# A single key stack in 64-row TensorE tiles, and a causal mask added on VectorE

### What is the reference?

```python
# per core: x (512, 256), ctx (64, 256); 16 heads of 16
def perceiver(x, ctx):                       # layer 0
    q, k, v = heads(x @ Wq + bq), heads(ctx @ Wk + bk), heads(ctx @ Wv + bv)
    x = x + softmax(q @ k.T / 4) @ v @ Wo + bo
    return x + gelu(x @ W1 + b1) @ W2 + b2
def decoder(x, ctx):                         # layer 1
    h = layernorm(x)
    q, k, v = rope(heads(h @ sa_wq + ..) / 4), rope(heads(h @ sa_wk + ..)), heads(h @ sa_wv + ..)
    s = where(tril, q @ k.T, -inf)           # 512 x 512 per head, causal
    x = x + softmax(s) @ v @ sa_wo + ..
    x = x + cross_attention(layernorm(x), ctx)
    return x + gelu(layernorm(x) @ fc1_w + ..) @ fc2_w + ..
```

### Which lines change?

The two key stacks become one that holds both heads' keys without zeros; each score and peak product then contracts over 64 rows and names its half of the array, `(64 * (j % 2), 0)`. The banks are laid out anew so that the products of one bank share a half. The mask matmuls go; the maxima come from one fused VectorE instruction for each head and token tile, which adds a float32 mask to the scores in place and reduces them. The clearing of the key stacks goes, and a key tile is copied in one instruction over 128 partitions. Exponentials and GpSimd selects cover the columns that a bank holds. The scheduler's model of hops, its durations, `MOVED` and `LEAN` are replaced, so the order of all steps is computed anew; these tables, about 150 lines, are left out here, as are the lines of the scheduler.

```diff
@@ -48,15 +48,13 @@
 
 
 SCORE_BANKS = [
-    [[(0, 0, 0, 256), (1, 0, 256, 256)], [(2, 0, 0, 256), (3, 0, 256, 256)],
-     [(j, 1, 128 * j, 128) for j in range(4)]],
-    [[(2 * m, k, 0, 256), (2 * m + 1, k, 256, 256)] for k in range(3) for m in range(2)]
-    + [[(j, 3, 128 * j, 128) for j in range(4)]],
+    [[(p, k, 0, 256 - 128 * k), (p + 2, k, 256 - 128 * k, 256 - 128 * k)] for k in range(2) for p in range(2)],
+    [[(p, k, 0, 256 if k < 3 else 128), (p + 2, k, 256 if k < 3 else 128, 256 if k < 3 else 128)]
+     for k in range(4) for p in range(2)],
 ]
 
 PEAK_BANKS = [
-    [[(0, 1, 0, 256), (1, 1, 256, 256)], [(2, 1, 0, 256), (3, 1, 256, 256)],
-     [(j, 0, 128 * j, 128) for j in range(4)]],
+    [[(p, i, 0, 128 * (i + 1)), (p + 2, i, 128 * (i + 1), 128 * (i + 1))] for i in (1, 0) for p in range(2)],
     [[(j, i, 0, 384 + 128 * i)] for i in range(2) for j in range(4)],
 ]
 
...
@@ -606,11 +678,11 @@
             ctx_cos, ctx_sin = sb("ctx_cos", [P, 8], c=c), sb("ctx_sin", [P, 2, 8], c=c)
             key_raw = {l: sb(f"key_raw{l}", [P, D], c=c) for l in CROSS_LAYERS}
             key_sin = sb("key_sin", [P, D], c=c)
-            behind = sb("behind", [P, P], c=c)
             kctx = {0: sb("kctx0", [P, PAIRS, 2 * S], F32R, c)}
             vctx = {0: sb("vctx0", [P, PAIRS, VW], c=c)}
 
-        kstack = [sb(f"kstack{p}", [P, PAIRS, T], F32R) for p in range(2)]
+        kstack = sb("kstack", [P, PAIRS, T], F32R)
+        sb("spare", [P, PAIRS, T])
 
 
         W["wq1"], W["wo1"] = hi_lo("wq1", [P, KT, D]), hi_lo("wo1", [P, KT, D])
@@ -624,7 +696,7 @@
 
         ident, cols = sb("ident", [P, P]), sb("cols", [P, N_COLS])
         rope_cos, rope_sin = sb("rope_cos", [P, NT, 8]), sb("rope_sin", [P, NT, 2, 8])
-        ident_bf, mask = sb("ident_bf", [P, P], BF16), sb("mask", [P, 4, P], BF16)
+        behind = sb("behind", [P, T])
         rows_bc = sb("rows_bc", [P, len(ROWS), D])
         pick = sb("pick", [P, H, S], F32R)
         minus_half = sb("minus_half", [P, TPH])
...
@@ -678,8 +750,15 @@
                     most[semaphore.name] = semaphore, value
             return most.values()
 
-        def kflip_ends(h, t, g):
-            return [end_of(e, ("kflip", 1, h, t, g)) for e, _ in parts_of(("kflip", 1, h, t, g))[1:]]
+        def head_rows(j):
+
+            return slice(HR * (j % 2), HR * (j % 2 + 1))
+
+        def ends_under_kstack():
+
+            ends = [end_of("dve", ("rows", 0, h, i)) for h in range(HALVES) for i in range(TPH)]
+            ends += [end_of("dve", ("cflip", 2)), end_of("act", ("cflip", 2)), end_of("dve", ("cvals", 2))]
+            return latest(*ends)
 
         def readers_before(pool, step):
 
@@ -961,22 +1040,17 @@
                 elif kind == "peak":
                     _, h, g, b = step
                     queries = [last_end(("qflip", 1, h, t, g // 2)) for t in range(TPH)]
-                    keys = [end for hh in range(h + 1) for t in range(TPH) for end in kflip_ends(hh, t, g // 2)]
+                    keys = [last_end(("kflip", 1, hh, t, g // 2)) for hh in range(h + 1) for t in range(TPH)]
                     for end in latest(*queries, *keys):
                         pe.wait_ge(*end)
-                    pe.wait_ge(*end_of("dve", ("mask",)))
                     for read in readers_before("bank", step):
                         pe.wait_ge(*read)
                     out = bank_of(step)
                     entries = PEAK_BANKS[h][b]
                     for n, (j, i, at, n_keys) in enumerate(entries):
                         t = 2 * g + j // 2
-                        mm(out[:, at:at + n_keys], qstack[h][:, t, i * P:(i + 1) * P],
-                           kstack[j % 2][:, t, 0:n_keys], n == 0, False)
-
-                    n, width = len(entries), entries[0][3]
-                    last = mm(out[:, 0:n * width].rearrange("p (a k) -> p a k", a=n)[:, :, width - P:],
-                              ident_bf[:], mask[:, 0:n, :], False, True)
+                        last = mm(out[:, at:at + n_keys], qstack[h][head_rows(j), t, i * P:(i + 1) * P],
+                                  kstack[head_rows(j), t, 0:n_keys], n == 0, n == len(entries) - 1, (HR * (j % 2), 0))
                 elif kind == "shift":
                     _, l, h, g = step
                     n = 4 if l == 1 else H
@@ -1015,8 +1089,9 @@
                     entries = SCORE_BANKS[h][b]
                     for n, (j, k, at, n_q) in enumerate(entries):
                         t = 2 * g + j // 2
-                        last = mm(out[:, at:at + n_q], kstack[j % 2][:, t, k * P:(k + 1) * P],
-                                  qstack[h][:, t, TH - n_q:TH], n == 0, n == len(entries) - 1)
+                        last = mm(out[:, at:at + n_q], kstack[head_rows(j), t, k * P:(k + 1) * P],
+                                  qstack[h][head_rows(j), t, TH - n_q:TH], n == 0, n == len(entries) - 1,
+                                  (HR * (j % 2), 0))
                 elif kind == "weigh":
                     _, h, g, k = step
                     acc = bank_of(("weigh", h, g, 0))
@@ -1163,11 +1238,10 @@
                 elif kind == "kflip":
                     _, _, h, t, g = step
                     n = tokens_of(h, t)
-                    for p in range(2) if last_engine(step) == "act" else range(1):
-                        act.wait_ge(*end_of("pool", ("clear_keys", p)))
-                        rows_ = slice(HR * p, HR * (p + 1))
-                        last = nc.scalar.activation(kstack[p][rows_, 4 * g:4 * g + 4, n * P:(n + 1) * P],
-                                                    src[rows_, :].rearrange("p (a n) -> p a n", a=4), ACT.Copy)
+                    for end in ends_under_kstack():
+                        act.wait_ge(*end)
+                    last = nc.scalar.activation(kstack[:, 4 * g:4 * g + 4, n * P:(n + 1) * P],
+                                                src[:].rearrange("p (a n) -> p a n", a=4), ACT.Copy)
                 elif kind == "shift":
                     _, l, h, g = step
                     n = 4 if l == 1 else H
@@ -1182,7 +1256,8 @@
                     for read in readers_before("probs", step):
                         act.wait_ge(*read)
                     u = unit("probs", step)
-                    last = nc.scalar.activation(probs[u][:], src[:], ACT.Exp, scale=SCALE)
+                    width = sum(columns_of(step)) if kind != "cscore" else 512
+                    last = nc.scalar.activation(probs[u][:, 0:width], src[:, 0:width], ACT.Exp, scale=SCALE)
                 elif kind == "cweigh":
                     _, l, h, w = step
                     if w == 0:
...
@@ -1440,10 +1509,11 @@
                 elif kind == "peak":
                     _, h, g, b = step
                     entries = PEAK_BANKS[h][b]
-                    n, width, i, j = len(entries), entries[0][3], entries[0][1], 4 * g + entries[0][0]
-                    last = nc.vector.tensor_reduce(neg_max[h][:, i, j:j + n],
-                                                   src[:, 0:n * width].rearrange("p (a k) -> p a k", a=n), AX.X, ALU.max,
-                                                   negate=True)
+                    dve.wait_ge(const_loaded["behind"], 16)
+                    for j, i, at, n_keys in entries:
+                        scores = src[:, at:at + n_keys]
+                        last = nc.vector.tensor_tensor_reduce(scores, scores, behind[:, T - n_keys:], -1.0, 3e38,
+                                                              ALU.add, ALU.min, neg_max[h][:, i, 4 * g + j:4 * g + j + 1])
                 elif kind == "tokens":
                     _, l, h, i = step
                     heads = src[:].rearrange("p (h c) -> p h c", c=VW)
@@ -1520,16 +1590,6 @@
                     tile = vself[:].rearrange("p i h c -> p (i h) c") if l == 1 else vctx[l][:]
                     nc.gpsimd.memset(tile[:, :, HD:HD + 1], 1.0)
                     last = nc.gpsimd.memset(tile[:, :, HD + 1:], 0.0)
-                elif kind == "clear_keys":
-                    p = step[1]
-
-                    for end in latest(*[end_of("dve", ("rows", 0, h, i)) for h in range(HALVES) for i in range(TPH)]):
-                        pool.wait_ge(*end)
-                    pool.wait_ge(*end_of("dve", ("cflip", 2)))
-                    pool.wait_ge(*end_of("act", ("cflip", 2)))
-                    pool.wait_ge(*end_of("dve", ("cvals", 2)))
-                    pool.wait_ge(*end_of("dve", ("mask",)))
-                    last = nc.gpsimd.memset(kstack[p][:].bitcast(F32), 0.0)
                 elif kind == "csine":
                     l = step[1]
                     pool.wait_ge(*end_of("dve", ("ckeys", l)))
@@ -1620,7 +1680,8 @@
                     _, h, g, b = step
                     pool.wait_ge(*end_of("act", step))
                     entries = SCORE_BANKS[h][b]
-                    t = probs[unit("probs", step)][:].rearrange("p (a q) -> p a q", a=len(entries))[:, :, 0:P]
```

(114 more changed lines are left out.)

55 lines of the change are left out of this document (34 added, 21 removed), and 14 rows, old and new, of tables (LEAN, MOVED).

### What does the profiler show before the change?

The page is one execution under the profiler, slowest core; times in us unless marked ns, Lnnn a source line. Parts: engine busy times, 40 slices in busy tenths (PEclk is TensorE's granted clock), DMA queues, the critical chain, the costliest instruction groups (busy, mean ns, idle before and its releaser), DMA issues. The chain is left out here.

```text
span 207.7 us, 4151 instructions; the slowest of 8 cores (203.9 to 207.9 us)
## 1 busy us (share of the span) xinstructions
PE 183.3 (88%) x1572; PEld 158.6 (76%) x1574; DVE 151.6 (73%) x330; ACT 114.2 (55%) x238; POOL 72.3 (35%) x94
## 2 busy tenths in 40 slices
PE   0298999999769996999979999999987999899992
PEld 0187997699669995999948576576676797799992
DVE  0338998778774889997997998815698785677541
ACT  2237668864202615574779944797454846734440
POOL 8015402182923046563363521234471301051000
PEclk9999999999988999699999999999999999999999
DMA  6998716443000000302102000000000000000101
GB/s 116 193 302 240 213 51 190 118 116 90 0 0 0 3 0 2 100 6 52 51 3 73 29 4 1 5 1 0 3 2 0 3 0 3 0 0 3 51 0 51
DMA packets 9426, 10.78 MB, mean 52 GB/s; under 512 B 1376, under 2 KB 8000, under 8 KB 9408
## 3 DMA queue, kind: packets, MB, share of 16 engines
q1 hardware_dynamic: 9408, 10.53, 18.6%
HBM read 9.97 MB, written 0.52 MB: 51 GB/s over the span
## 5 line engine op out<-in xcount | busy, mean ns | idle before, releaser
L1185 ACT ACTIVATE probs<-bank 128x512 f32<-128x512 f32 x56 | 29.7, 601 | 10.1 <-PE bank L814 10.0
L1213 ACT ACTIVATE gelu<-bank,cols 128x256 f32<-128x256 f32 x32 | 15.0, 475 | 27.3 <-PE bank L814 27.1
L1444 DVE TENSOR_REDUCE neg_max<-bank 128x1 f32<-128x384 f32 (+3 forms) x44 | 25.1, 630 | 1.8 <-PE bank L814 1.8
L814 PE MATMUL bank<-down_w_hi,hid_hi 128*128 128x256 f32 x64 | 19.3, 302 | 3.2 <-DVE hid_lo L1479 3.2
L1473 DVE CAST hid_hi<-gelu 128x256 fp32r<-128x256 f32 x28 | 15.0, 536 | 9.7 <-ACT gelu L1213 9.7
L1624 POOL TENSOR_SCALAR_AFFINE_SELECT probs<-probs 128x256 f32<-128x256 f32 (+1 forms) x24 | 12.6, 529 | 22.0 <-ACT probs L1185 21.4
L814 PE MATMUL bank<-down_w_lo,hid_hi 128*128 128x256 f32 x64 | 18.9, 295 | 0.0
L814 PE MATMUL bank<-down_w_hi,hid_lo 128*128 128x256 f32 x64 | 18.7, 293 | 0.0
L814 PE MATMUL bank<-turned_hi,up_w_hi 128*128 128x256 f32 x64 | 18.3, 286 | 0.1
L814 PE MATMUL bank<-turned_hi,up_w_lo 128*128 128x256 f32 x64 | 17.9, 280 | 0.0
L814 PE MATMUL bank<-turned_lo,up_w_hi 128*128 128x256 f32 x64 | 17.9, 280 | 0.0
(11 more groups left out here) (169 smaller groups left out, 534.5 us busy)
## 6 DMA issues: line engine op xcount, KB each, us to landing
stage<-in_w SPq DMA_DIRECT2D x16, 256.0 KB, 3.1
rows_bc<-in_rows SPq DMA_DIRECT2D x1, 896.0 KB, 7.8
stream<-in_x SPq DMA_DIRECT2D x2, 256.0 KB, 5.2
stage<-in_wq SPq DMA_DIRECT2D x2, 256.0 KB, 4.3
ctx_ck<-in_ck SPq DMA_DIRECT2D x2, 256.0 KB, 6.2
ctx_rows<-in_ctx_rows SPq DMA_DIRECT2D x1, 512.0 KB, 8.0
stage<-in_wo SPq DMA_DIRECT2D x2, 256.0 KB, 6.0
ctx_cv<-in_cv SPq DMA_DIRECT2D x2, 256.0 KB, 6.8
```

What stands on the lines that cost most here:

```text
L814: return nc.tensor.matmul(out, stationary, moving, start=start, stop=stop, **kw)
L1185: last = nc.scalar.activation(probs[u][:], src[:], ACT.Exp, scale=SCALE)
L1213: last = nc.scalar.activation(into[:], src[:, 0:TH], ACT.Gelu_apprx_tanh, bias=col("b11" if l else "b10", c))
L1444: last = nc.vector.tensor_reduce(neg_max[h][:, i, j:j + n], src[:, 0:n * width].rearrange("p (a k) -> p a k", a=n), AX.X, ALU.max, negate= ...
```

### How fast was the old version?

| | us |
|---|---|
| time, median of 3 runs (lowest to highest) | 212.05 (210.19 to 212.19) |
| span of the profiled execution, first to last instruction | 207.7 |
| TensorE busy (matmuls) | 183.3 |
| TensorE busy (weight loads, beside matmuls) | 158.6 |
| VectorE busy | 151.6 |
| ScalarE busy | 114.2 |
| GpSimd busy | 72.3 |

### Faster or slower?

The kernel now needs 4.7% less time.

The changed kernel takes 201.4 us (median of 4 runs, 199.8 to 204.7) against 211.3 us (4 runs of the kernel before, taken beside it): ratio 0.953, 95% interval 0.947 to 0.959, a gain of 9.9 us. The span of the profiled execution fell from 207.9 us (core 5) to 199.9 us (core 7).

A forecast was written before the change was run, and what follows sets the result against it. No engine alone bounds self-attention; TensorE, VectorE and ScalarE are all nearly full. TensorE gives up about 14 us, the others take 4 to 8, so 5 to 6 us reach the end: 206.5 us, range 200 to 213.

The forecast's parts named there:

- The clearing of the key stacks was on GpSimd, long before the stage; I count neither.: Ahead of self-attention: the dropped key-stack clearing on GpSimd and the halved key copies, both counted as no gain.
- The order of all steps is computed anew; that can add or cost some us.: Whole kernel: new step order and steps changing engines may add or cost some us; only widens the range.
- TensorE gives up about 14 us, the two others take 4 to 8, 5 to 6 us reach the end.: Self-attention: TensorE loses about 14 us, nearly full VectorE and ScalarE gain 4 to 8, so 5 to 6 reach the end.
- The first size: Self-attention, TensorE: about 14 us given up, from 11.3 us of mask products and 2 to 4 us of overlapping products.
- the row halves: Score and peak products on TensorE: 64-row products in different row halves may overlap, priced at 2 to 4 us.
- The second: Self-attention: VectorE and ScalarE together take on 4 to 8 us; VectorE +3.7, ScalarE at most +4.8.
- held equal: Second half, VectorE: 32 reductions become 32 fused instructions of the same width, about equal at 0.630 us.
- 419 and 290: First half, VectorE: 12 reductions (7.6 us) become 16 instructions at 0.419 and 16 at about 0.29 us, 11.3 us, so +3.7.
- the bound of 4.8: ScalarE in self-attention: 16 half-wide exponentials for 8 full ones of 0.601 us, at most +4.8 us.
- The rival, a fused instruction 0.4 us dearer and 222 us,: VectorE: write-back makes 64 fused instructions 0.4 us dearer, 26 us; kernel near 222 us; slower in any way 0.16.

### Why was the prediction right in direction and wrong in its sum?

The prediction was 206.5 us, 5 to 6 us faster, within 200 to 213; the kernel took 201.4 us, 9.9 us faster. Direction and range held; the gain was nearly twice the forecast and came from elsewhere, so that the time fell inside the range is owed to its width and not to the sum behind it.

**The main cause.** The gain is made ahead of self-attention's scores, not by the mask matmuls: in the new order of the steps TensorE no longer waits there for VectorE instructions that GpSimd holds up, and the first peak product (queries times keys, for the row maxima) begins at 79.6 us and not at 91.3. With the arithmetic of before put back into the new order (mask matmuls, plain reductions, 128-row products) the kernel still took 202.65 us, ratio 0.959 against 0.953 for the whole change. That kernel also keeps the single key stack, with no clearing and half as many key copies.

**"The clearing of the key stacks was on GpSimd, long before the stage; I count neither."** This step, a term put at nothing, failed. The clearing is off the stage but not off the path: while GpSimd cleared for 6.97 us, a VectorE cast of 0.29 us lasted 4.97 us, and TensorE waited 3.21 us for what stood behind it. With the clears shrunk to 128x8 in the old order, the kernel took 208.7 us, ratio 0.985. That is 2.7 to 3.2 us, about three tenths of the gain, and it stood in the trace of before: the group of these casts has a mean of 536 ns, where most take 290. What the halved key copies gave was not tried apart.

**"The order of all steps is computed anew; that can add or cost some us."** This step failed too: it was left to the range and was the largest term. With the clearing out of both, the old order took 208.7 us and the new one, with the old arithmetic, 202.65: some 6 us, in which the halved key copies and the new bank layout are included. It could have been bounded from the trace: between 40 us and the first peak TensorE was idle 5.5 us and the clock was at 0.93, and VectorE instructions beside GpSimd lasted 1.4 to 1.5 us and not 0.3 to 0.7. With the clears shrunk and GpSimd's work at 75 to 91 us cut to 16 columns, the old order took 204.8 us, ratio 0.971; this run takes GpSimd's own time off the way to the keys as well. What of the new order did it was not tried apart: a scheduler that counts the time VectorE and GpSimd hold each other up, steps moved from VectorE to other engines, or the priorities.

**"TensorE gives up about 14 us, the two others take 4 to 8, 5 to 6 us reach the end."** The first size held: 11.3 us of masks are gone, and the row halves save 2.8 us of busy time on one core. The second was too small: VectorE's maxima took 12.9 us more, not 3.7, because each of the 64 fused instructions is followed by a read of its accumulator of 139 ns. The 32 of unchanged width, held equal, cost 0.18 us more each (721 + 139 against 680 ns at 512 columns), and the others take 449 and 323 ns before their read, where 419 and 290 were put. ScalarE's 16 half-wide exponentials cost 396 ns each, 16 x 0.396 - 8 x 0.604 = +1.5 us, inside the bound of 4.8. And of the 5 to 6 us little reached the end: between the new order with the old and with the new arithmetic lie 1.25 us of medians, inside the intervals. From the first peak to the last score seven cores take 53.1 to 53.5 us with the new arithmetic, where the old one in the same order took 56.6 to 58.2; but the slowest core takes 57.8, with the clock at 0.88, and it sets the time.

**The rival, a fused instruction 0.4 us dearer and 222 us,** did not come: the addition is 0.18 us at 512 columns. The danger lay elsewhere. With the mask matmuls of 128 rows put among the 64-row products, in the same order, the kernel took 227.0 us. With the whole new body in the old scheduler's order it took 232.4 us; there TensorE waited up to 5.3 us at once for GpSimd and VectorE and the clock fell to 0.50, and the parts of that loss were not tried apart.

### What carries over to other kernels?

A GpSimd instruction that nobody waits for can still set the pace, by the VectorE instructions that run beside it: compare the mean of a VectorE group with its median or least, and look at what GpSimd does where they differ. Where a change also replaces the order of a kernel, price the waits and stretched instructions of the old order first, and test the order and the arithmetic apart. Keep products of one tile form together on TensorE: here mask matmuls of 11.3 us, in another form than the products around them, cost some 22 us more than among products of their own form.

### What did the runs show of the hardware?

- Two GpSimd clears one behind the other held a VectorE cast, both ends of it in on-chip memory (SBUF), until both had ended: 4.97 us for 0.29, on all eight cores.
- A change between 64-row and 128-row products cost TensorE 0.14 us at full clock (0.58 against 0.30 us for a cycle with two changes); where products were in long runs the 64-row form was the shorter one, 1.48 against 1.76 us for 14.
- A fused add and minimum with an accumulator on VectorE is two records: 323, 449, 590 and 721 ns for 128, 256, 384 and 512 columns in a bank, and 139 ns for the read.
- Two SBUF-to-SBUF copies of 1 MB in runs of 1 KB took 9.0 and 14.1 us to land and made a 256 KB load behind them 5.6 to 7.0 us late for TensorE.
